# Attention with denominators summed by DMA: two buffers of totals, one count a chunk, gate steps placed anew, normalisation on ScalarE

**Profile.** One profiled execution on the slowest core, in us unless ns is written; L12 is line 12 of the kernel. 1 busy time (PEld: TensorE's weight loads), 2 busy tenths in 40 slices (PEclk: granted clock), 3 DMA queues, 4 the chain that ended last, 5 costly groups with the idle time before them and its releaser, 6 DMA issues. The chain is left out here.

```text
span 3142.2 us, 38484 instructions
## 1 busy us (share of the span) xinstructions
PE 2915.7 (93%) x12987; PEld 1894.2 (60%) x13088; DVE 2507.8 (80%) x3698; ACT 1721.5 (55%) x1869; POOL 1596.3 (51%) x971
## 2 busy tenths in 40 slices
PE   8999999999999998989987888999898989998998
PEld 6778877787777766678875443434343443434443
DVE  6988887888888977788888988586868787677857
ACT  5666666666665566667653144454544445353544
POOL 3555554554554434256544036565665656575720
PEclk9999999999999999999997789898999999899989
DMA  9999998999988787689985468686877879596931
GB/s 376 346 344 349 347 330 318 346 337 333 345 319 318 283 296 256 241 294 358 353 296 174 124 181 202 161 206 171 205 183 186 202 174 218 146 221 154 215 83 48
DMA packets 169837, 788.57 MB, mean 251 GB/s; under 512 B 17841, under 2 KB 23729, under 8 KB 104113
## 3 DMA queue, kind: packets, MB, share of 16 engines
q1 hardware_dynamic: 139296, 681.63, 60.8%
q0 software_dynamic: 28224, 102.77, 17.6%
q10 hardware_dynamic: 2128, 1.78, 0.2%
HBM read 674.96 MB, written 2.10 MB: 215 GB/s over the span
## 5 line engine op out<-in xcount | busy, mean ns | idle before, releaser
L572 DVE TENSOR_TENSOR adj_lo<-raw,adj_hi 128x2048 fp32r<-128x2048 f32 x512 | 1197.1, 2357 | 238.0 <-ACT adj_hi L373 235.9
L373 ACT ACTIVATE adj_hi<-raw 128x2048 fp32r<-128x2048 f32 x512 | 978.7, 1916 | 482.2 <-DMA raw<-adj_t_dram 317.2
L1011 ACT ACTIVATE E<-psum 128x512 f32<-128x512 f32 x1024 | 578.6, 596 | 656.8 <-PE psum L1115 562.2
L1253 DVE CUSTOM_DVE_ANT_0 masked<-psum,mask_q 128x512 bf16<-128x512 f32 x896 | 572.2, 686 | 211.7 <-PE psum L1082 208.2
L935 POOL TENSOR_TENSOR E_pair<-E 128x1024 f32<-128x1024 f32 x210 | 522.8, 2489 | 356.6 <-DMA E_sum<-E_pair 113.4
L453 PE MATMUL psum<-adj_hi,x_hi 128*128 128x512 f32 x2048 | 586.3, 409 | 35.0 <-POOL x_lo L337 19.0
L1115 PE MATMUL psum<-Q,K 98*128 98x512 f32 x1024 | 596.1, 616 | 10.6 <-ACT E L1011 9.5
L460 PE MATMUL psum<-adj_lo,x_hi 128*128 128x512 f32 x2048 | 557.1, 394 | 14.7 <-DVE adj_lo L572 14.5
L456 PE MATMUL psum<-adj_hi,x_lo 128*128 128x512 f32 x2048 | 558.2, 395 | 4.2 <-issue 4.2
L453 PEld LDWEIGHTS psum<-adj_hi,x_hi 128*128 128x128 f32 x2048 | 386.7, 191 | 144.9 <-issue 39.7
L460 PEld LDWEIGHTS psum<-adj_lo,x_hi 128*128 128x128 f32 x2048 | 386.1, 190 | 107.8 <-DVE adj_lo L572 27.4
(11 more groups left out here) (154 smaller groups left out, 2234.4 us busy)
## 6 DMA issues: line engine op xcount, KB each, us to landing
raw<-adj_t_dram SPq DMA_DIRECT2D x448, 1024.0 KB, 7.0
E_sum<-E_pair POOLq DMA_DIRECT2D x196, 512.0 KB, 5.6
raw<-adj_dram SPq DMA_DIRECT2D x64, 1024.0 KB, 5.8
raw_q<-adj_dram SPq DMA_DIRECT2D x128, 512.0 KB, 5.6
raw_t<-adj_t_dram SPq DMA_DIRECT2D x128, 512.0 KB, 4.7
K<-E SPq DMA_DIRECT2D x96, 64.0 KB, 2.0
out_dram<-y SPq DMA_DIRECT2D x8, 256.0 KB, 5.9
w_sb<-weights_dram ACTq DMA_DIRECT2D x1, 960.0 KB, 8.8
```

The lines of the kernel that those rows point to most:

```text
L373: act.activation(adj_hi[:, slot, :], raw[:, slot, :], ACT.Copy, **sums)\
L572: nc.vector.tensor_tensor(adj_lo[:, slot, :], raw[:, slot, :], adj_hi[:, slot, :].bitcast(F32), ALU.subtract)\
L1011: act.activation(E[:, exp_slot(t), h * CHUNK:(h + 1) * CHUNK], bank(h % 2), ACT.Exp)\
L1253: nc.vector.tensor_tensor_reduce(out=masked[:, number % 2, :], in0=src, in1=mask_q[:, at:at + CHUNK], scale=1.0, scalar=FLOOR, op0=ALU.add ...
```

**Starting point.**

- median of three runs: 3131.88 us
- profiled execution: 3144.0 us
- its span, first to last instruction: 3142.2 us
- busy: PE, DVE, ScalarE, POOL: 93%, 80%, 55%, 51% of the span
- mean granted TensorE clock: 0.947
- first part, then first keys and maxima: to 1690 us, to 1828 us
- eight chunks: 1828 to 3142 us

**Task.**

```python
attn = einsum('nhc,mhc->hnm', q, k) / sqrt(32)
neg = where(adj == 0, -inf, attn);  m = max(neg, axis=-1)
e = where(adj == 0, 0, exp(neg - m));  denom = sum(e, axis=-1)
out = einsum('hnm,mhc->hnc', e / denom, v)
x_r = x @ Ws + bs
beta = sigmoid(concat([out, x_r, out - x_r]) @ Wb)
x = layernorm(x + beta * x_r + (1 - beta) * out)
```

**Patch.** Four things. `E_sum` gets two buffers, used by chunks in turn, and all 15 later pairs are moved by DMA, so a chunk has one `count`, in tile 5. DVE's `divide` and `mix` become steps of their own ahead of the masks of tiles 8 and 12; `xr`, `gate`, `turn`, `rest` stand in odd tiles 7, 9, 9 and 13. `finish_norm` now makes only `shift` = -mean x rstd on DVE, ahead of tile 18's masks, and ScalarE applies the norm in tile 19; the store moves to tile 20. `maximum` comes four tiles after its last score instead of two (the last one excepted), the queries four tiles later. To make room, four of the six bias rows move to `rows_1`, which lives in the first part only.

```diff
-        rows = sb("rows", [P, 6, D])
+        rows = sb("rows", [P, 2, D])
...
+            rows_1 = sb("rows_1", [P, 4, D], where=part)
...
-        E_sum = sb("E_sum", [P, HEADS * CHUNK])
+        E_sum = sb("E_sum", [P, 2, HEADS * CHUNK])
...
-        MOVED = PAIRS - 2
+        MOVED = PAIRS - 1
...
-        XR_AT, GATE_AT, TURN_AT, REST_AT, NORM_AT, STORE_AT = 6, 7, 8, 10, 14, 18
-        QUERY_AT = (15, 17, 19, 21)
+        COUNT_AT, XR_AT, DIVIDE_AT, GATE_AT, TURN_AT, MIX_AT, REST_AT, NORM_AT, STORE_AT = 5, 7, 8, 9, 9, 12, 13, 18, 20
+        QUERY_AT = (19, 21, 23, 25)
...
-                    order[t + 2].insert(0, ("maximum", c + 1, tile))
+                    order[t + 4 if tile < QT - 1 else t + 2].insert(0, ("maximum", c + 1, tile))
...
-                            if q == 0 and c > 0:
-                                pool.wait_ge(counted, 2 * (c - 1) + 1)
-                            elif q == 1 and c > 0:
-                                pool.wait_ge(counted, 2 * c)
-                            elif q > 1:
-                                pool.wait_ge(sum_in[hp], 16 * (MOVED * c + q - 1))
+                            if q == 0:
+                                at_least(pool, counted, c - 1)
+                            else:
+                                at_least(pool, sum_in[hp], 16 * (MOVED * c + q - 1))
...
-                            pool.tensor_tensor((E_pair if q else E_sum)[:, part_], E[:, q % 2, part_],
+                            pool.tensor_tensor(E_pair[:, part_] if q else E_sum[:, c % 2, part_], E[:, q % 2, part_],
                                                E[:, 2 + q % 2, part_], ALU.add).then_inc(pair_added, 1)
-                            if 1 <= q <= MOVED:
+                            if q > 0:
...
-                                pool.dma_start(E_sum[:, part_], E_pair[:, part_], accum_op=ALU.add)\
+                                pool.dma_start(E_sum[:, c % 2, part_], E_pair[:, part_], accum_op=ALU.add)\
                                     .then_inc(sum_in[hp], 16)
...
+                def apply_norm(c):
+                    act.wait_ge(shift_ready, c + 1)
+                    for t in range(QT):
+                        last = act.activation(y[:, t, :], y[:, t, :], ACT.Identity, scale=norm_rstd[:, t:t + 1],
+                                              bias=shift[:, t:t + 1])
+                    last.then_inc(y_ready, 1)
...
+                                if c > 0 and t == NORM_AT + 1:
+                                    apply_norm(c - 1)
...
-                def count(c, part):
+                def count(c):
...
-                    elif part == 0:
+                    else:
                         for hp in range(2):
                             pe.wait_ge(sum_in[hp], 16 * MOVED * (c + 1))
-                    else:
-                        pe.wait_ge(pair_added, 2 * PAIRS * (c + 1))
...
-                        if c > 0 and t in (1, 3):
-                            count(c - 1, t // 2)
-                        if c > 0 and t == 3:
+                        if c > 0 and t == COUNT_AT:
+                            count(c - 1)
                             gate_parts(c - 1)
...
-                    chain.link(nc.vector.tensor_copy(denoms[:, :], den[:, den_cols[0]]))
-                    if c < NC - 1:
-                        chain.link(nc.vector.tensor_tensor(denoms[:, :], denoms[:, :], den[:, den_cols[1]], ALU.add))
+                    chain.link(nc.vector.tensor_copy(denoms[:, :], den[:, den_cols]))
...
-                    norm_end(dve, LAST_NORMS + 2 + c, QT, y, y).then_inc(y_ready, 1)
+                    dve.wait_ge(rstd_ready, LAST_NORMS + 2 + c + 1)
+                    nc.vector.scalar_tensor_tensor(shift[:, :], norm_mv[:, 0:QT, 0], -1.0, norm_rstd[:, 0:QT],
+                                                   op0=ALU.mult, op1=ALU.mult).then_inc(shift_ready, 1)
...
+                        if c > 0 and t == DIVIDE_AT:
+                            divide(c - 1)
+                        if c > 0 and t == MIX_AT:
+                            mix(c - 1)
+                        if c > 0 and t == NORM_AT:
+                            finish_norm(c - 1)
                         if t % 2 == 0 and t + 2 < NT:
                             make_mask_t(c, t // 2 + 1)
...
-                        if c > 0 and t == XR_AT:
-                            divide(c - 1)
-                        if c > 0 and t == NORM_AT:
-                            finish_norm(c - 1)
```

More of the change, by code:

```diff
@@ L53 @@
 (BUV1, BUV2, BVU1, BVU2, BMSG, BIR, BIZ, BIN, BHR, BHZ, BHN) = range(11)
-(RUV3, RVU3, RBV, RBS, RWX, RWD) = range(6)
+(RBV, RBS) = range(2)
+(RUV3, RVU3, RWX, RWD) = range(4)
 CONSTANTS = 15
@@ L354, in load_constant @@
                         dst, src = ((w_sb[:, :, :], weights), (cols[:, :], bias_cols),
-                                    *((rows[:, r, :], bias_rows[r].partition_broadcast(P)) for r in range(6)),
+                                    *((rows[:, r, :], bias_rows[r].partition_broadcast(P)) for r in range(2)),
+                                    *((rows_1[:, r, :], bias_rows[2 + r].partition_broadcast(P)) for r in range(4)),
                                     (wq_sb[:, :, :], wq_rep), (wk_sb[:, :], wk), (bq_sb[:, :], bq_rep),
@@ L559, in constants @@
                                 .then_inc(head_setup, 1)
-                        chain.link(nc.vector.tensor_tensor(rows[:, RWX, :], rows[:, RWX, :], rows[:, RWD, :],
+                        chain.link(nc.vector.tensor_tensor(rows_1[:, RWX, :], rows_1[:, RWX, :], rows_1[:, RWD, :],
                                                            ALU.subtract))
                         for g, of in enumerate((ws_sb[:, :], rows[:, RBS, :])):
-                            chain.link(nc.vector.tensor_tensor(rows[:, RWD, :], of, rows[:, RWX, :], ALU.mult))
-                            chain.link(nc.vector.tensor_reduce(gate_x[:, g:g + 1], rows[:, RWD, :], AX.X, ALU.add))
+                            chain.link(nc.vector.tensor_tensor(rows_1[:, RWD, :], of, rows_1[:, RWX, :], ALU.mult))
+                            chain.link(nc.vector.tensor_reduce(gate_x[:, g:g + 1], rows_1[:, RWD, :], AX.X, ALU.add))
                         nc.vector.tensor_scalar(gate_x[:, 1:2], gate_x[:, 1:2], 0.5, None, ALU.mult)\
@@ L617, in tail @@
                                 per_tile(pre[:, :]), per_tile(scratch(before, k)),
-                                rows[:, r3:r3 + 1, :].broadcast_to([P, PT, D]), ALU.add).then_inc(pre_ready, 1)
+                                rows_1[:, r3:r3 + 1, :].broadcast_to([P, PT, D]), ALU.add).then_inc(pre_ready, 1)
                             dve.wait_ge(pre_ready, pair + 1)
@@ L919, in _ @@
                     for q in range(PAIRS):
-                        if c > 0 and 2 * q == REST_AT + 2:
+                        if c > 0 and 2 * q == REST_AT + 1:
                             rsqrt(pool, LAST_NORMS + 2 + c - 1, QT)
@@ L1024, in _ @@
                 gate(NC - 1)
+                apply_norm(NC - 1)
             @block.tensor
@@ L1127, in sum_values @@
                     mm.then_inc(summed, 1)
-                def count(c, part):
-                    if part == 0:
-                        pe.wait_ge(max_read, QT * min(c + 2, NC))
-                        at_least(pe, gate_parts_read, c)
+                def count(c):
+                    pe.wait_ge(max_read, QT * min(c + 2, NC))
+                    at_least(pe, gate_parts_read, c)
                     if c == NC - 1:
                         pe.wait_ge(last_added, 2 * (NT - 1))
-                    elif part == 0:
+                    else:
                         for hp in range(2):
                             pe.wait_ge(sum_in[hp], 16 * MOVED * (c + 1))
-                    else:
-                        pe.wait_ge(pair_added, 2 * PAIRS * (c + 1))
                     for t in range(QT):
                         for h in range(HEADS):
-                            at = den_cols[part].start + HEADS * t + h
-                            src = (E_sum, E_pair)[part][:, h * CHUNK + t * P:h * CHUNK + (t + 1) * P]
-                            mm = nc.tensor.matmul(bank(ROW_BANK)[:, at:at + 1], src, ones[:, 0:1],
-                                                  start=True, stop=True)
+                            at = den_cols.start + HEADS * t + h
+                            mm = nc.tensor.matmul(bank(ROW_BANK)[:, at:at + 1],
+                                                  E_sum[:, c % 2, h * CHUNK + t * P:h * CHUNK + (t + 1) * P],
+                                                  ones[:, 0:1], start=True, stop=True)
                     mm.then_inc(counted, 1)
@@ L1191, in _ @@
                 side(("xr", NC - 1))
-                count(NC - 1, 0)
+                count(NC - 1)
                 gate_parts(NC - 1)
@@ L1283, in side @@
                             .then_inc(side_read, 1)
-                        dve.wait_ge(side_read, number + 1)
```

(12 more changed lines are left out.)

13 lines of the change are left out of this document (7 added, 6 removed).

**Predicted.** Two bounds per chunk: PE's own path, 147.6 us, and POOL's add, DMA issue and landing, 157.2; the longer sets 157 against 169.0. Six chunks at 12.0 plus 9 in the last save 81 us: 3051 us, range 3003 to 3095.

**After the run.** Run time went down by 1.6%.

The changed kernel takes 3086.06 us (median of four runs, 3084.28 to 3087.5) against 3134.78 us for the kernel before in four runs (3129.5 to 3142.95): a ratio of 0.984, 95% interval 0.982 to 0.987. The forecast was 3051 us. The profiled execution took 3087.5 us around a span of 3085.7. Against the profiled 3144.0 of before it is 56.5 us shorter, and the parts are: start of the attention 1828.1 to 1824.7, chunk 0 153.8 to 147.6 (150.3 in a repeat), chunks 1 to 6 from 169.0 to 161.9 each (42.6 in all), last chunk 146.3 to 142.0 (137.4 in the repeat).

A forecast was written before the change was run, and what follows sets the result against it.

The forecast's parts named there:

- The chain: Denominators: POOL's add, DMA issue and landing in E_sum set about 10.2 us a pair of tiles once POOL runs late.
- PE's path of 147.6: PE's own time per chunk: 167.8 less 8.6, 5.9, 1.6, 2.4 and 1.7 of savings.
- The rival in which PE sets the pace: Chunks 1 to 6: POOL stays on time, each gains 21.4 us, giving 2995 us; chance 0.2.
- the chain's sum: Per chunk: 16 pairs x 10.2 = 163.2, less 2.0, less 6.0, plus 2.0, makes 157.2 us, longer than PE's own time.
- plus 2.0 of that stall of 8.0 which the lateness doesn't hide: Count and gate's products in tile 5: POOL's lateness hides most of their 8.0 us; 2.0 shows, bounds 0 and 8.0.
- five pairs at 9.0: Behind the count's stall, five of POOL's pairs are on time at 9.0 us instead of 10.2, saving 6.0 a chunk.
- First count gone: Tiles 1 and 2: removing the first count and its low clock saves 8.6 us a chunk, bounds 3.63 and 8.6.
- DVE's steps: Divide and mix ahead of masks escape waiting beside POOL's adds: 5.9 us saved at tile 9, 1.6 at tiles 5 to 8.
- rival 3: POOL is late when the moved DVE steps come, so they wait as before: chunks of 163 us, 3087 us total; chance 0.14.
- Normalisation: Tile 19: four ACTIVATEs on ScalarE take 1.2 us (0.8 to 2.4), half showing; saves 2.4 us a chunk.
- The store: SyncE's queue: waits one tile ahead of the next loads, which wait for later masks; costs nothing, 4.3 us if uncovered.
- rival 2: Count in tile 5 waits for the fifteenth pair's DMA, PE stands 1 to 3 us: 3087 us; chance 0.03.

The follow-up runs named there:

- the chain taken away: Changed kernel without its accumulating DMAs into E_sum, POOL's adds kept, so the denominators of seven chunks hold the first pair only: 2990.88 us, ratio 0.952.
- the count in parts: Changed kernel with its one count cut into four parts in tiles 4 to 7, gate's products in 8 and 9, divide, gate, turn later: 3040.21 us, 0.970.
- count alone: Kernel before with only two E_sum buffers, fifteen pairs moved by DMA and one count in tile 5: 3090.71 us, ratio 0.984.
- everything else: Changed kernel with one E_sum buffer, fourteen pairs moved and two counts in tiles 1 and 3, as before: 3138.35 us, ratio 1.000.

**Why the prediction was too low.**

It asked for 3051 us and got 3086, 35 more, inside its range; the chunks, at 161.9, are outside the 153 to 160 that it gave as its sign. From its own terms: 6 x (161.9 - 157) = 29 in the chunks and 9 - 4.3 = 5 in the last one, less 6 + 3 that chunk 0 and the first part were shorter, for which it had no term; these make 24.5, the profiled 3087.5 against its 3063. The other 10.6 is the step from profile to median: 12 us were taken off for the difference of before, and after the profiled execution lies 1.4 above its median.

**The bound was named rightly, for most of a chunk.** The chain is what holds tiles 13 to 31 up, and its removal gives 14.0 us. PE's path of 147.6 was measured at 147.9 with the chain taken away, but that the two agree is partly luck: the steps on DVE and the normalisation, 5.9 + 1.6 + 2.4 = 9.9 in that sum, were worth 5.6. The rival in which PE sets the pace fell for the reason that the prediction gave against it: chunk 0 goes from 147.6 to 137.5 without the chain.

**The step that failed** is the chain's sum, in the term "plus 2.0 of that stall of 8.0 which the lateness doesn't hide". Measured, the pair with the stop takes 19.5 us where the others take 9.8, so 9.7 is added: the stop is exposed in full, and above the bound of 8.0. The stop's size was off by little (tiles 5 and 6 take 18.3 in the chunk shown, 17.7 on average, where 16 to 17 was forecast). What was wrong is the premise that POOL is late at that place, so that its lateness could hide the stop. Pairs 0 and 1 together take 15.5 us, 4.0 less than two others and not 2.0 less, and in all six chunks POOL waits for exponentials at pair 1 and is on time when the stop comes. PE doesn't wait for POOL there: tiles 5 and 6 take the same without the chain. The larger of two sums over a whole chunk was therefore the wrong form. PE sets tiles 2 to 12 with the stop in them, the chain most of the rest, and the two add up. The pace was sized well: 10.2 less five pairs at 9.0 make 157.2 / 16 = 9.8 a pair on average, which was measured, though the five quick pairs do not stand in a group behind the stop.

Why the chain takes back what the moved steps save in tiles 2 to 12, but not what the count in parts saves there (5.5 us, and 2.1 more behind), is not shown.

**First count gone:** 8.6 in tiles 1 and 2 was 17.2 - 9.7 = 7.5 from the chunk cut before to chunk 2 after, 6.4 on average (16.2 to 9.8), and the chunk gained 7.1. All of it comes from this part: count alone gives the same time, everything else 1.000.

**DVE's steps** went half as predicted. The denominator step is free of waiting in every chunk (0.17), and the blends (1.14) in five of six, 11.1 us of blends in all against 25.8. The subtraction waits in those five (2.48 to 2.78); in the sixth it takes 0.69 and the blends behind it wait (3.13). The two together take 3.6 to 3.9 us in every chunk, where the sign was below 2.5. "Ahead of the masks POOL's two adds are over if POOL is on time" was right with its condition, and the condition didn't hold: POOL was late at tile 12 (its add waits 3.58 us for a landing), as in rival 3, whose 3087 us is what came. That the number fits is luck: the steps that wait cost nothing here, as count alone shows, and time taken from DVE's steps is hidden under the chain. The Trainium skill, page "SBUF — State Buffer", section "SBUF: two separate sides", has an exclusive lock on the ports that DVE and GpSimd share, and the timelines agree: 2.57 us beside an add, 0.69 where no add runs.

**Normalisation:** four ACTIVATEs took 1.64 us, not 1.2; inside the bounds, and no time on the path. The group of ScalarE, ns min/median/max:

```profile
L994 ACT ACTIVATE y<-y,shift,norm_rstd x32: 478/482/493, 2069.1 to 3082.6; 128x128 f32<-128x128 f32 x32
```

The Trainium skill, page "ScalarE: Activation LUTs", section "What ACT_TABLE_LOAD costs", gives 186 ns + 0.833 ns a column, 93 more for each pointer operand and 93 of overlap between neighbours. The estimate from it is 479 ns for one with scale and bias and 1.64 us for four, and the trace agrees (482 ns, 1.64 us). An interpolation between 206 (4 columns) and 596 (512) has no such term.

**The store** was costed at nothing with a bound of 4.3 if its cover goes. The cover went (loads 15.8 us apart, tiles 22 and 23 at 13.6), and the cost is still nothing, by the store in tile 24: the reason written down was wrong, the number right, because the chain hides it.

**The fifteenth pair's DMA** was not waited for (rival 2): in the whole run only POOL's adds wait for landings in `E_sum`, and in chunk 2 PE works without a gap up to the count.

**What to carry over.**

When two bounds lie close, as here PE's 148 us and the chunk's 162 with the chain, take one away by itself before working on what waits beside it: without the chain the moved steps were worth 34 us, under it none. A stop on one engine is hidden by another engine's lateness only where that other engine is late; look at what its waits just ahead of the stop are for, and if it is on time there, add the two. A long block of small matmuls can cost more than its own time, so try it in parts between large matmuls: the parts took as long as the block (3.8 and 4.01 us), and the chunk was 7.0 us shorter, as much as the whole change had brought.

**What was not expected of the hardware.**

The same 16 dot products cost 4.01 us in one block, and with the gate's products behind them the clock is at 0.50 for about 10 us; in four parts of 0.95 us, one a tile, it stays at 1.00. Two pairs of loads started 3.7 us apart instead of 7 to 14 go with landings of `raw_q` of up to 13.8 us (9.6 before), median 6.8 in place of 5.6. And the accumulating DMA of half a pair never landed under 4.5 us, neither with the DMA engines at a share of 0.83 nor at 0.77, while the median moved only from 5.6 to 6.1.
